# One sparse-graph plus mixture-of-experts layer: two routing groups of eight tiles in place of three groups

### What is the reference?

```python
def gnn(x, adj):                       # x is already layer-normalised
    mask = (adj > 0).astype(x.dtype)
    deg = jnp.sum(mask, axis=1, keepdims=True)
    agg = mask @ x / jnp.maximum(deg, 1.0)
    self_f, nb_f = x @ W_self + b_self, agg @ W_nb + b_nb
    return relu(concatenate([self_f, nb_f], -1) @ W_comb + b_comb)

def ffn(x):                            # x is already layer-normalised
    top_v, top_i = jax.lax.top_k(softmax(x @ gate_w + gate_b), 2)
    top_w = softmax(top_v)
    out = zeros_like(x)
    for e in range(8):                 # w1[e]: 256 x 1024, w2[e]: 1024 x 256
        ce = jnp.sum(jnp.where(top_i == e, top_w, 0.0), axis=-1)
        out += ce[..., None] * (relu(x @ w1[e] + b1[e]) @ w2[e] + b2[e])
    return out

x = x + gnn(layernorm(x), adj)
x = x + ffn(layernorm(x))
```

### What does the change do?

The rows are routed in two groups of eight tiles, so nothing of the second group is routed within the aggregation loop; all of it falls into the first steps of the expert stage, and GpSimd sends its eight tiles two at a time after the first four slot tiles. The number of slot tiles that run on the first table rises from eight to nine. VectorE works out the output rows of a slot tile in f32 (targets), where GpSimd did it in int32. SyncE issues the first w1 half and the first three row loads within the aggregation loop; the eight clearing stores are issued two at a time behind steps 4 to 7, where they were four at a time ahead of steps 5 and 6; its last wait, on the second table and on all sends, stands ahead of step 8 and no longer step 7. In the projection stage the pieces of the weight norms and splits are moved to other tiles. Two tiles of memory are shared (place with lshift, mine with gates).

```diff
     RING = 4
-    GROUPS = ((0, 8), (8, 5), (13, 3))
+    GROUPS = ((0, 8), (8, 8))
     G = 8
-    FIRST = 8
+    FIRST = 9
     R2 = R - FIRST
-    assert NT == 2 * E and KD == 2 and FIRST <= (2 * G * P - E * (P - 1)) // P
+    assert NT == 2 * E and KD == 2 and FIRST * P < 2 * G * P - E * (P - 1) + P
...
         iota_r = sb("iota_r", [P, R], F32)
-        token = sb("token", [P, NT], I32)
+        token = sb("token", [P, NT], F32)
         minus_half = sb("minus_half", [P, NT], F32)
...
         chosen_now = sb("chosen_now", [P, E], F32)
-        place = sb("place", [P, G, E], F32)
-        mine = sb("mine", [P, 2, G, E], F32)
+        place = lshift
+        mine = gates
         dest = sb("dest", [P, 2, G], F32)
...
         t_left = sb("t_left", [P, R], F32)
-        beyond = sb("beyond", [P, R], I32)
+        beyond = sb("beyond", [P, R], F32)
         tile_expert = sb("tile_expert", [P, R], I32)
...
         zeros = sb("zeros", [P, ROW], F32)
-        dst_now = sb("dst_now", [P, 2], I32)
+        dst_now = sb("dst_now", [P, RING], I32)
         act32 = raw_last[:, 0:KI * P].rearrange("p (c s) -> p c s", c=KI)
...
             sp.dma_start(hslots[E * REGION:E * REGION + P], zeros[:]).then_inc(s_zero, 16)
+            def load_rows(t, v):
+                row = sp.value_load(tile_row[0:1, bass.ds(t, 1)], min_val=0, max_val=E * REGION)
+                sp.dma_start(xg[:, v], hslots[bass.ds(row, P)]).then_inc(s_xg[v], 16)
+            def expert_of(t):
+                return sp.value_load(tile_expert[0:1, bass.ds(t, 1)], min_val=0, max_val=E - 1)
+            def load_up(e, dst, u):
+                sp.dma_start(dst, W1S[:, bass.ds(e, 1), 0].rearrange("p a k i -> p (a k) i")).then_inc(s_wnow[u], 16)
+            def load_first():
+                for i in range(GROUPS[0][1]):
+                    sp.wait_ge(s_scat[i], 32)
+                sp.wait_ge(s_agg, NT - 1)
+                for t in range(3):
+                    load_rows(t, t)
             for s in range(NT):
...
                     sp.dma_start(x1[:, u], x_t[s]).then_inc(s_x[u], 16)
+                if s == NT - 2:
+                    sp.wait_ge(s_table, 1)
+                    sp.wait_ge(s_whi, 2 * NT)
+                    sp.wait_ge(s_wlo, NT)
+                    load_up(expert_of(0), w1h_first, 0)
                 if s == NT - 1:
...
                     sp.dma_start(b2_all, b2.rearrange("e d -> (e d)").partition_broadcast(P).rearrange("p (e d) -> p e d", e=E)).then_inc(s_b2, 16)
+                    load_first()
                 if s >= 1:
...
                         load_w(w)
...
-            sp.wait_ge(s_table, 1)
-            sp.wait_ge(s_whi, 2 * NT)
-            sp.wait_ge(s_wlo, NT)
-            load_up(expert_of(0), w1h_first, 0)
-            for i in range(GROUPS[0][1]):
-                sp.wait_ge(s_scat[i], 32)
-            sp.wait_ge(s_agg, NT - 1)
-            for t in range(3):
-                load_rows(t, t)
             sp.wait_ge(s_agg, NT)
...
                         wait(sp, s_yg, t - 2)
-                        wait(sp, s_dst, t - 2)
                     load_rows(t + 1, (v + 1) % RING)
             for t in range(2, FIRST):
-                if t == FIRST - 3 or t == FIRST - 2:
-                    sp.wait_ge(s_zrow, 1)
-                    for e in range(E // 2):
-                        zero_rows(e + (t - FIRST + 3) * E // 2)
                 if t == FIRST - 1:
...
                 step(t, t % RING, t // RING)
+                if 4 <= t < 4 + E // 2:
+                    sp.wait_ge(s_zrow, 1)
+                    for e in range(2 * (t - 4), 2 * (t - 4) + 2):
+                        zero_rows(e)
             slot_steps(sp, step)
...
                 pool.tensor_tensor(halves[:, D:2 * D], h32[:, r % 2], halves[:, 0:D], ALU.subtract).then_inc(s_hlo, 1)
-            SENT = {10: (0, 1), 11: (2, 3), 12: (4, 5), 13: (6, 7), 15: (8, 9)}
+            SENT = {10: (0, 1), 11: (2, 3), 12: (4, 5), 13: (6, 7)}
             for s in range(NT):
...
             def step(t, v, k, last_of_round=False):
                 u = v % 2
                 pool.nop(nofuse=True)
-                wait(pool, s_xg[v], 16 * (k + 1))
-                pool.nop(nofuse=True)
-                token_now = xg[:, v, D + E:D + E + 1].bitcast(I32)
-                pool.tensor_tensor(dst_now[:, u:u + 1], token_now, beyond[:, bass.ds(t, 1)], ALU.add).then_inc(s_dst, 1)
                 wait(pool, s_dst, t + 1)
...
                 pool.nop(nofuse=True)
-                pool.indirect_dma_start(out=out, out_offset=AT(ap=dst_now[:, u:u + 1], axis=0),
+                pool.indirect_dma_start(out=out, out_offset=AT(ap=dst_now[:, v:v + 1], axis=0),
                                         in_=yg[:, u], in_offset=None, bounds_check=N - 1, oob_is_err=False,
...
             rows_low(NT - 2)
-            dispatch(10)
-            dispatch(11)
             rows_low(NT - 1)
-            dispatch(12)
             for u in range(2):
...
             for t in range(FIRST):
-                if t == 2:
-                    dispatch(13)
-                    dispatch(14)
-                if t == 3:
-                    dispatch(15)
                 step(t, t % RING, t // RING)
+                if t <= 3:
+                    dispatch(8 + 2 * t)
+                    dispatch(9 + 2 * t)
             pool.wait_ge(s_table, 3)
...
                 act.activation(XH[:, t, 0:D], z_ps[t % 2][:, 0:D], ACT.Copy).then_inc(s_zh, 1)
                 k, q = divmod(t, 4)
+                if t == 1:
+                    weight_norm(0, 0)
+                if q == 2:
+                    weight_norm(k, 1)
+                if q == 3 and k < EARLY:
+                    weight_norm(k + 1, 0)
                 if q < 2 and k >= 1:
                     weight_high(k - 1, q)
-                if q >= 2:
-                    weight_norm(k, q - 2)
             def rows_high(r):
...
             relu(e, 1, 1, 0)
-            exp_all(2)
+            exp_all(1)
             relu(e, 1, 1, 1)
...
             relu(e, 2, 0, 0)
-            exp_second(2)
+            exp_second(1)
             relu(e, 2, 0, 1)
...
                 k, q = divmod(t, 4)
-                if k >= 1:
-                    if q == 0:
-                        weight_scale(k - 1)
-                    if q == 1:
-                        low_part(k - 1, 0)
-                    if q == 3:
-                        low_part(k - 1, 1)
+                if q == 3 and k < EARLY:
+                    weight_scale(k)
+                if q == 1 and k >= 1:
+                    low_part(k - 1, 0)
+                if q == 2 and k >= 1:
+                    low_part(k - 1, 1)
                 if t == 7:
...
                 meta = hrow[:, begin:begin + n, D:ROW]
-                dve.tensor_copy(meta[:, :, E].bitcast(I32), token[:, begin:begin + n]).then_inc(s_meta, 1)
+                dve.tensor_copy(meta[:, :, E], token[:, begin:begin + n]).then_inc(s_meta, 1)
                 dve.tensor_tensor(gates[:, 0, 0:n], pick[:, 0, 0:n], over_e(gate0[:, 0:n]), ALU.mult).then_inc(s_gates, 1)
...
                 dve.tensor_copy(xgT[:, u], bank[0][:, 0:2 * P].bitcast(F16).rearrange("p (j s) -> p j s", s=P)).then_inc(s_xgc, 1)
+            def targets(t, v):
+                dve.tensor_tensor(dst_now[:, v:v + 1], xg[:, v, D + E:D + E + 1], beyond[:, bass.ds(t, 1)], ALU.max).then_inc(s_dst, 1)
             def rows_out(t, v, e, next_rows=None):
...
                     wait(dve, s_add, (t - 1) * 16)
+                if is_step(t, 0, R - 3):
+                    targets(t + 2, (v + 2) % RING)
                 dve.tensor_scalar(yg[:, u], y32, xg[:, v, bass.ds(e + D, 1)], None, ALU.mult).then_inc(s_yg, 1)
...
             split(0, 0, 1)
+            for t in range(2):
+                targets(t, t)
             rows_turned(2, 0)
             logits(NT - 1)
-            route_shift(2)
+            route_shift(1)
             e = expert_of(0)
             split(1, 1, 0)
-            route_first(2)
+            route_first(1)
             split(1, 1, 1)
-            route_second(2)
+            route_second(1)
             rows_out(0, 0, e, (3, 1))
...
             split(2, 2, 0)
-            route_gates(2)
+            route_gates(1)
             split(2, 2, 1)
-            destinations(2)
+            destinations(1)
             rows_out(1, 1, e, (4, 0))
+            tiles_left()
             step(3, 3, 0)
-            tiles_left()
             step(4, 0, 1)
...
             row_limits()
-            step(6, 2, 1)
-            step(7, 3, 1)
+            for t in range(6, FIRST):
+                step(t, t % RING, t // RING)
             slot_steps(dve, step)
...
                 project(t)
-                if t % 4 == 0 and t >= 4:
-                    weight_norm(t // 4 - 1)
+                if t % 4 == 3 and t // 4 < EARLY:
+                    weight_norm(t // 4)
                 if t == 6 or t == 10:
...
                 wait(pe, s_sum, g)
-                if g == 1:
```

(9 more changed lines are left out.)

### What did one profiled run look like?

How to read it: one execution, slowest core, us unless ns; L and a number is a source line. 1 busy time by engine, 2 the same in 40 slices (tenths; PEclk the granted TensorE clock), 3 DMA queues, 4 the chain that set the end, 5 groups by cost and what they waited for, 6 DMA issues and landing times.

```text
span 456.5 us, 13293 instructions
## 1 busy us (share of the span) xinstructions
PE 360.2 (79%) x4089; PEld 313.8 (69%) x4090; DVE 287.3 (63%) x759; ACT 222.2 (49%) x471; POOL 160.6 (35%) x203
## 2 busy tenths in 40 slices
PE   0825985888896677299565699999999899999980
PEld 0712552787785666288564589888999799989970
DVE  1594575899998978659436355555655466655550
ACT  1223877578865531155222255554555455555530
POOL 3211000244442787373631123333333333333341
PEclk9966998699997998889978899999999999999996
DMA  7999943766563474564461355544554445454510
GB/s 173 339 375 349 367 92 125 216 147 126 124 130 68 114 160 145 188 220 139 123 191 23 117 142 141 140 131 133 142 139 134 115 144 142 136 137 136 142 14 0
DMA packets 41109, 69.83 MB, mean 153 GB/s; under 512 B 5028, under 2 KB 30824, under 8 KB 40936
## 3 DMA queue, kind: packets, MB, share of 16 engines
q1 hardware_dynamic: 31608, 52.31, 33.2%
q0 software_dynamic: 9456, 16.94, 20.8%
HBM read 45.32 MB, written 12.77 MB: 127 GB/s over the span
## 4 chain that ended last, share of the span: by engine, by line
PE 32%; DMA 23%; DVE 23%; issue 9%; POOL 4%; SPq 3%; ACT 3%; DVEq 1%; POOLq 1%; ACTq 0%
DMA out_dram<-XL,dst_now 17%; PE bank L1311 4%; PE bank L1313 4%; PE bank L1312 4%; PE bank L1322 4%; PE bank L1323 4%; PE bank L1324 4%; DMA XH<-W1S 3%; DVE W1S L782 3%; DVE W2S L782 2%; POOL hslots L479 2%; DMA hrow<-in_x_dram 2%; DVE maskT L693 2%; PE bank L1206 1%; PE bank L1149 1%
## 5 line engine op out<-in xcount | busy, mean ns | idle before, releaser
L656 ACT ACTIVATE raw_last<-bank,biasA,scaleA 128x128 f32<-128x128 f32 x312 | 117.3, 456 | 126.8 <-PE bank L1313 126.8
L1311 PE MATMUL bank<-junk,XH 128*128 128x128 f16 x608 | 119.7, 221 | 17.3 <-DMA XH<-W1S 13.8
L1313 PE MATMUL bank<-junk,W1S 128*128 128x128 f16 x624 | 123.0, 222 | 0.0
L521 POOL DMA_INDIRECT out_dram<-XL,dst_now x39 | 67.8, 1738 | 156.0 <-DMA out_dram<-XL,dst_now 82.2
L1312 PE MATMUL bank<-junk,XH 128*128 128x128 f16 x608 | 119.6, 221 | 0.0
L1322 PE MATMUL bank<-W2S,hrow 128*128 x312 | 86.1, 276 | 6.6 <-DVE hrow L1082 6.6
L1080 DVE CAST hrow<-raw_last 128x512 f16<-128x512 f32 x78 | 33.4, 428 | 89.2 <-ACT raw_last L656 86.6
L1323 PE MATMUL bank<-W2S,hrow 128*128 x312 | 86.1, 276 | 0.0
L1324 PE MATMUL bank<-W2S,hrow 128*128 x312 | 86.0, 276 | 0.0
L1311 PEld LDWEIGHTS bank<-junk,XH 128*128 128x128 f16 x608 | 60.1, 99 | 25.4 <-DMA XH<-W1S 14.9
L1149 PE MATMUL bank<-XH,maskT 128*128 128x257 f16 x256 | 63.5, 288 | 1.7 <-DVE maskT L693 1.1
(11 more groups left out here) (215 smaller groups left out, 614.5 us busy)
## 6 DMA issues: line engine op xcount, KB each, us to landing
XH<-W1S SPq DMA_DIRECT2D x38, 512.0 KB, 3.2
adj_rows<-in_adj_dram POOLq DMA_DIRECT2D x16, 512.0 KB, 5.1
W2S<-in_L_ffn_w_dram SPq DMA_DIRECT2D x8, 1024.0 KB, 13.5
W1S<-in_L_ffn_w_dram SPq DMA_DIRECT2D x7, 1024.0 KB, 12.5
maskT<-hslots SPq DMA_DIRECT2D x39, 132.5 KB, 2.1
hrow<-in_x_dram SPq DMA_DIRECT2D x4, 512.0 KB, 9.9
x<-in_x_dram SPq DMA_DIRECT2D x16, 128.0 KB, 2.3
out_dram<-x SPq DMA_DIRECT2D x16, 128.0 KB, 1.7
```

Of the source, the lines that this page charges most:

```text
L521: pool.indirect_dma_start(out=out, out_offset=AT(ap=dst_now[:, u:u + 1], axis=0), in_=yg[:, u], in_offset=None, bounds_check=N - 1, oob_is ...
L656: ins = act.activation(act32[:, c], src, ACT.Relu, scale=scaleA[:, bass.ds(e, 1)], bias=biasA[:, bass.ds(e, 1), c:c + 1].rearrange("p a c ...
L1311: pe.matmul(dst, hi, xgT[:, u, kd], start=(kd == 0), stop=False)
L1313: ins = pe.matmul(dst, lo, xgT[:, u, kd], start=False, stop=(kd == KD - 1))
```

### How fast was the old version?

| | |
|---|---|
| time, median of 3 runs | 460.17 us (457.63 to 461.77) |
| the profiled execution | 458.33 us, span 456.5 us |
| TensorE matmul busy | 360.2 us (79%) |
| VectorE busy | 287.3 us (63%) |
| ScalarE busy | 222.2 us (49%) |
| GpSimd busy | 160.6 us (35%) |

### Did it help?

The edit saved 3.7% of the run time.

| | before | after |
|---|---|---|
| median, 4 runs each on one chip | 458.99 us (457.63 to 461.77) | 442.06 us (439.35 to 445.76) |
| profiled execution, span | 458.33 us, 456.5 us | 445.76 us, 444.0 us |

The ratio after to before is 0.9629 (95% interval 0.9542 to 0.9716). The profiled execution of after is the slowest of its four, so the two spans differ by 12.5 us where the medians differ by 16.9 us.

The account below looks back on a forecast made before the run. TensorE is busy nearly without a break from 262 us, so gains can only come ahead of that. 460.2 - 8 - 9.5 - 2 = about 441 us, range 432 to 452.

Parts of the forecast that it names:

- the start: Expert stage's first transpose, with no routing in the aggregation loop, comes near 185.5 instead of 193.6 us: -8 us.
- the first slot tiles: Expert stage: tile 8's w1 load goes out about 52 us in, where it was 62 us: -9 or -10 us.
- the projection: Projection stage: TensorE's 4.6 us wait for the last norm's squares, moved a tile earlier, loses about 2 us.
- The sends as the limit: Ahead of tile 8's w1 load: GpSimd's 16 sends with three output adds, some 27 us, become the limit.
- The other side: Expert stage: output adds stretch GpSimd's row to some 45 us, tile 8 10 us later, 466 us; slower by over 1%: 0.04.

### Why the prediction held in the sum and missed in its steps

The kernel was predicted at 441 us, 432 to 452, and took 442.06 us, 0.963 of before. Of the 16.9 us two causes are shown, about 5 us each. The first is the moving of the weight norms and splits to other tiles of the projection stage: with these pieces alone put back on their old tiles the kernel takes 447.21 us. The second is the ninth first slot tile: with the clearing stores where they were before, eight first tiles take 448.26 us and nine take 443.18 us. Of the rest, some 4 us lie at the start of the expert stage. There, taking the routing out of the loop and loading the first rows early each seem to do the whole by themselves: with either one undone the first transpose still comes within half a microsecond of 185.35 us. The two undone together were not tried. That leaves some 3 us that no run isolates. The row counts, made ahead of slot tile 3 and no longer behind it, are a candidate argued from the traces alone; the output rows that VectorE works out in place of GpSimd are another, and were not put back alone. Neither shows from tile 10 on: from its load to the last matmul it is 175.4 us before and 175.3 us after.

**The sum.** The terms were -8 us at the start, -9.5 us in the first slot tiles and -2 us in the projection, 19.5 us in all. The profiled executions of before and after give -3.9, -6.4 and -4.3 us, 14.6 us together, where the medians give 16.9; the profiled execution after the change is its slowest of four. Two terms were too large and one too small. The term of the first slot tiles was meant for tile 8's w1 load, at 52 us in place of 62 us after the stage's start; from the stage's first transpose that load came at 56.15 us in place of 62.58. That the sum came within 1.1 us of the time is in part luck: the errors of the terms nearly cancel, and the base of 460.2 us was 1.2 us above the median of 458.99 us that the result is compared with.

**The start.** The prediction let the first transpose of the expert stage come at 185.5 us by the routing and the order alone, before any gain of the projection. It came at 185.35 us, but 4.3 us of that are the projection's. The step that failed is that the rows would go out as soon as the routing was gone. SyncE puts the first w1 load ahead of a store of rows, then waits 4.3 us for that store to land before it loads the next x (1.2 us with the store ahead), then puts 1 MB of b2 ahead of the rows, which TensorE could use only 3.95 us after their issue. With the store ahead of the w1 load and the rows ahead of b2 the first transpose came at 182.26 us. The kernel was not faster by it (444.43 us), since TensorE then waited 3.42 us for the next w1 load behind b2.

On this the Trainium skill, "DMA: Bandwidth & Descriptors", section "Queues, rings and completion order", states that on each DMA engine the descriptors of one issuing engine's queue are consumed in ring order. The trace agrees: the same row load took 3.95 us from issue to use behind the 1 MB and 2.2 us ahead of it.

**The sends as the limit.** The prediction said that SyncE's stop ahead of tile 8's w1 load waits for GpSimd's sends of the second group and that these become the limit. Their size was right: 26.1 us from the first to the end of the last (209.33 to 235.45 us), where 27 were predicted. Their role was not. With three routing groups the last send goes out 13.6 us earlier, and tile 8's load only 1.75 us. In the changed kernel SyncE is held first by VectorE's output of slot tile 4, until 235.04 us, behind which the last row load and the last two clearing stores go out, and then by these two stores for another 1.9 us. The last send, issued at 234.49 us, had landed by then, as none took more than 3.9 us, and VectorE's row limits, which close the second table, were written by 236.29 us. SyncE's waits in the changed kernel, from 226 to 243 us:

```profile
SPq L357 <- DVE XL L1074: 6.8, 1, 6.8
SPq L427 <- DMA hslots<-zeros: 1.9, 1, 1.9
```

In the kernel before, the same stop, there ahead of tile 7's load, was almost all a wait for VectorE's row limits. Its longest SyncE wait from 236 to 252 us:

```profile
SPq L381 <- DVE beyond L991: 11.0, 1, 11.0
```

So the stop ends by what VectorE does in its order, and by the stores behind it, and not by the sends. VectorE is itself not busy all that time: in both kernels it sat idle 3.09 us for TensorE's transposes just ahead of the output that ends the stop. No run made the tables earlier, so this part is read from the waits and not shown.

The stop ends 57.5 us after the stage's first transpose before, and with the old clearing stores 56.3 us with eight first tiles and 57.5 us with nine. So one more tile ahead of it is 5 us of work done in that time: with eight TensorE waits 4.98 us for tile 7's w1 half, and with nine it has no wait there. The shorter wait at tile 5 (TensorE's 8.04 us for w1 before, 2.66 us with eight first tiles and four clearing stores at the same place, where the counts come earlier) is mostly given back at the stop: the stretch from the first transpose to tile 10's load is 74.4 us, and it was 75.6 us before.

**The projection.** The prediction named TensorE's wait of 4.6 us for the squares of the last norm. That wait is still 4.4 us, so this step failed, and the term came out larger for another reason. What went are three waits of TensorE of 0.72, 1.44 and 1.44 us in the middle of the stage. ScalarE, in its order, stood waiting 1.14 to 1.85 us for a weight's scale, and the turned tile behind it came late to TensorE. One such row from ScalarE's timeline of before; after, the row of the same operation, at 57.40 us, has no wait:

```profile
60.07 1.15 ACT L586 ACTIVATE W2S<-W1S,w_scale 128x1024 f16<-128x1024 f32 x1 [1.85 <-DVE w_scale L795]
```

**The other side.** The rival, that each output add must land before the next and stretches GpSimd's row to 45 us, did not come about: the adds landed during the sends between them. Its 466 us does not add up either: with the terms for the start and the projection kept, 460.2 - 8 - 2 + 10 is 460.2 us.

### What carries over to other kernels?

When a stage runs ahead of a table that another engine is still building, find the end of that build before costing the waits on the way: here SyncE's stop ends 54 to 58 us into the stage in eight of nine profiled executions, sends early or late, and work added ahead of it (one more tile, 5.1 us) counts. Before two single profiled executions are set against each other part by part, look at the granted clock of the parts: here a wait longer by 1.85 us and 4 us at a clock of 0.65, where the other had 1.00, make a part 3.4 us longer with the same code in it. Before a wait that a transfer ends is taken as removed, read what stands ahead of that transfer in its engine's order, and what will stand there next. An engine that works in order hands on its waits: 1.85 us of ScalarE waiting for a scale cost TensorE 1.44 us two steps on, and moving small pieces to other tiles was worth about as much as any other part of the change, 5.1 us.

### What did the runs show of the hardware that was not expected?

A small load on SyncE is quick or slow by what was issued ahead of it. The first row load of the expert stage (132.5 KB) was used by TensorE 3.5 to 5.3 us after its issue in the six profiled executions where a load of 1 MB had been issued 1.5 us ahead of it, and 4.1 us after it where the 1 MB had been issued 3.6 us ahead and a w1 load of 512 KB 1.6 us ahead. It took 2.4 us in the kernel before, with the 1 MB 5.6 us ahead and the same w1 load 1.6 us ahead, and 2.2 us where the 1 MB was issued behind it and the w1 load 3.9 us ahead. So the delay goes with the 1 MB and not with the w1 load; no run changed the size of the 1 MB load alone.

The granted clock behind a wait of TensorE differs between executions, also where the code at that place is the same. Behind a wait of 3.56 us for w1 it was 0.65 for 4 us, and behind one of 3.49 us at the same place it was 1.00.
